# The ternary product computed straight into token rows, and the mixing matmul and the end of the conv thread moved to later steps

**Trace summary.** How to read it: one execution, slowest core, us unless ns; L and a number is a source line. 1 busy time by engine, 2 the same in 40 slices (tenths; PEclk the granted TensorE clock), 3 DMA queues, 4 the chain that set the end, 5 groups by cost and what they waited for, 6 DMA issues and landing times.

```text
span 2583.0 us, 53943 instructions
## 1 busy us (share of the span) xinstructions
PE 2273.5 (88%) x21540; PEld 1769.7 (69%) x21540; DVE 1819.6 (70%) x4601; ACT 1447.3 (56%) x3347; POOL 604.7 (23%) x931
## 2 busy tenths in 40 slices
PE   1556999998999999899999989999999999999988
PEld 1345777776777777677777777777777777776766
DVE  5766777768767776876777687667767766766644
ACT  3644655556555555656555565655556555555644
POOL 0111222222122222312223231222223122222202
PEclk9757898998989899898989989898998989899979
DMA  4310000000000000000000000000000000000000
GB/s 160 123 36 10 20 19 11 10 20 20 20 20 20 11 10 20 20 20 20 20 11 10 20 20 19 20 19 11 10 20 20 20 20 19 11 1 11 2 10 10
DMA packets 83114, 57.47 MB, mean 22 GB/s; under 512 B 67888, under 2 KB 67888, under 8 KB 80944
## 3 DMA queue, kind: packets, MB, share of 16 engines
q1 hardware_dynamic: 82864, 54.02, 7.5%
HBM read 35.14 MB, written 18.87 MB: 21 GB/s over the span
## 4 chain that ended last, share of the span: by engine, by line
PE 65%; DVE 19%; ACT 5%; POOL 2%; issue 2%; DVEq 0%; POOLq 0%; ACTq 0%
PE banks L500 42%; PE banks L584 3%; PE banks L568 3%; DVE ln_stats_a L1194 3%; PE banks L511 3%; PE banks L599 3%; PE banks L595 2%; PE banks L553 2%; PE banks L574 2%; PE banks L545 2%; ACT after_attention_a L1150 2%; ACT work_a L974 1%; PE banks L652 1%; DVE tokens_b L1235 1%; DVE ln_stats_b L1194 1%
## 5 line engine op out<-in xcount | busy, mean ns | idle before, releaser
L500 PE MATMUL banks<-region_b,hi_w 128*128 128x288 f16 x2048 | 381.0, 287 | 0.0
L900 POOL TENSOR_TENSOR region_b<-qT_b,region_b 128x288 f16<-128x288 f32 x256 | 219.9, 863 | 570.2 <-ACT region_b L1117 570.1
L500 PE MATMUL banks<-xT_hi_b,hi_w 128*128 128x288 f16 x1024 | 310.1, 303 | 1.0 <-DVE xT_lo_b L1223 1.0
L500 PE MATMUL banks<-xT_lo_b,hi_w 128*128 128x288 f16 x1024 | 309.5, 302 | 0.0
L500 PE MATMUL banks<-xT_hi_b,lo_w 128*128 128x288 f16 x1024 | 308.8, 302 | 0.0
L500 PE MATMUL banks<-region_b,lo_w 128*128 128x288 f16 x1024 | 293.3, 286 | 0.0
L500 PEld LDWEIGHTS banks<-region_b,hi_w 128*128 128x128 f16 x2048 | 201.3, 98 | 49.9
L1098 ACT ACTIVATE h_steps<-banks,descale 128x288 int16<-128x288 f32 x256 | 128.0, 500 | 136.7 <-PE banks L500 136.7
L1269 DVE TENSOR_REDUCE row_max_b<-banks 72x16 f32<-72x576 f32 x128 | 95.5, 746 | 133.4 <-PE banks L553 132.0
L838 POOL TENSOR_TENSOR work_a<-kvT_a,pair 128x288 f32<-128x288 f32 x128 | 93.8, 738 | 359.7 <-PE banks L584 218.2
L1367 DVE TENSOR_SCALAR tokens_ab<-h_steps 128x288 f32<-128x288 int16 x256 | 93.6, 366 | 72.8 <-ACT h_steps L1098 72.3
(11 more groups left out here) (296 smaller groups left out, 6559.0 us busy)
## 6 DMA issues: line engine op xcount, KB each, us to landing
kvT_a<-conv_out SPq DMA_DIRECT2D x64, 144.0 KB, 3.5
out_tokens<-region_b SPq DMA_DIRECT2D x16, 576.0 KB, 3.8
after_attention_a<-in_x SPq DMA_DIRECT2D x13, 576.0 KB, 3.9
conv_out<-after_attention_a SPq DMA_DIRECT2D x13, 576.0 KB, 2.9
region_b<-in_w SPq DMA_DIRECT2D x6, 1024.0 KB, 4.8
region_b<-in_q SPq DMA_DIRECT2D x2, 1024.0 KB, 5.4
lo_w<-in_o SPq DMA_DIRECT2D x2, 1024.0 KB, 9.5
lo_w<-in_w SPq DMA_DIRECT2D x2, 1024.0 KB, 4.8
```

The lines of the kernel that those rows point to most:

```text
L500: r = mm(dst, wp[:, c, cols], xp[:, c, :], start=(c == 0 and k == 0), stop=(c == chunks - 1 and k == 2))
L900: pool.tensor_tensor(al[:, g, :], hs[:, g % FB, :], ah[:, g, :], ALU.subtract).then_inc(al_ok.sem, 1)
```

**Old kernel.**

- time, median of 3 runs: 2584.24 us (2584.20 to 2584.82)
- profiled execution, its own time: 2584.76 us
- profiled execution, span: 2583.0 us
- granted TensorE clock, mean of the span: 0.907
- TensorE matmuls busy: 2273.5 us, 88%
- VectorE busy: 1819.6 us, 70%
- ScalarE busy: 1447.3 us, 56%
- GpSimd busy: 604.7 us, 23%
- chain that ended last: PE 65%, DVE 19%, ACT 5%, POOL 2%, issue 2%

**Reference program.**

```python
# x: (128, 512, 6, 6). _gn: 32 groups of channels; _ln_t: LayerNorm over channels
def _L2_ffn_ref(x, weight):
    w_scale = jnp.maximum(jnp.mean(jnp.abs(weight)), 1e-06)
    w_quant = jnp.clip(_ste_round(weight / w_scale), -1.0, 1.0)
    a_scale = jnp.clip(jnp.max(jnp.abs(x), axis=-1, keepdims=True), 1e-08, None)
    x_quant = jnp.clip(_ste_round(x * (Q_MAX / a_scale)), -Q_MAX, Q_MAX)
    y = jnp.einsum('bsi,oi->bso', x_quant, w_quant)
    y = y * (w_scale * (a_scale / Q_MAX))
    return y
...
    x = x + _L0_conv_ref(_gn(x), ...)   # pooled 3x3 cells, squeeze-excite over 32 heads, upsampled sigmoid gate
    x = x + _L1_conv_ref(_gn(x), ...)   # the same with other parameters
    t = _to_tokens(x)                   # (128, 36, 512)
    t = t + _L2_attn_ref(_ln_t(t), L2_attn_Wq, L2_attn_Wk, L2_attn_Wv, L2_attn_Wo)   # 16 heads, causal
    t = t + _L2_ffn_ref(_ln_t(t), L2_ffn_weight)                                    # ternary weight, rows rounded to 8 bits
    t = t + _L3_attn_ref(_ln_t(t), ...)                                             # 32 heads over 8 groups, with biases
    t = t + _L3_ffn_ref(_ln_t(t), L3_ffn_W1, L3_ffn_W2)                             # 512 -> 2048 -> 512, rounded, gelu
    x = _from_tokens(t, x)
```

**Modification.** The ternary product is written with 96 tokens as the stationary operand and the weights (512 columns) as the moving one, so that it leaves rows of tokens in PSUM: 12 matmuls of 96x512. VectorE's residual addition reads these banks directly; ScalarE's four evictions and the 12 transposes of this product are left out. The weight scale is multiplied into the 96x3 row peaks by one more VectorE instruction.

The conv thread has 45 steps instead of 41. In the new thread the first mixing matmul is in step 14 and the second in step 35, the features still in step 8 and now in step 29. Its last 4 steps run near the start of the next body (after 1, 3, 5 and 6 steps of A), the other 41 in the later half as before; the order strings are new, and all engines have the same one now. The store of the output is issued ahead of that of the conv result. The strings of the first body and of the prologue are changed in the same way and are left out here, as are those of the other engines: the new ones equal the one shown.

```diff
-        ln_chain = {n: sig(f"ln_chain_{n}", 2 + (4 if n == 1 else 0)) for n in ("in", 1, 3)}
+        ln_chain = {n: sig(f"ln_chain_{n}", 2 + (5 if n == 1 else 0)) for n in ("in", 1, 3)}
...
-        MIX_AFTER = 5
+        MIX_AFTER = 7
+        LATE_CONV = 4
         CONV_STEPS = 31 + 2 * MIX_AFTER
...
         LOOP = {
             'pe': (
-                'BBBBABBBABABABABABABABABABABABBABBABABBAABABABABABABBABBACAB'
-                'BBBACABACBACBCACAACCCCBCCACCABBCCBBCBCBABCCCCBCACCBCCCCABCCCA'
-                'ACBCBBCBACCBCCBCBCBACBA'),
+                'BBBBABBBCABACABACBABCABABABABABABBABBABABBBAABABABABABABBABB'
+                'ACAABBBBCACABABACABACCBACCCACBCBCCBCCCBBCBACBCBCACCCCBCCCCAB'
+                'AACBBCBCBCACBCCBCBCCCCBACBA'),
...
-            for which in set(order):
+            for which in set(order) - {"S"}:
                 assert next(threads[which], None) is None, which
+
+        def steady_conv(order, early, rest):
+
+            kept = []
+            for which in order:
+                if which == "C":
+                    kept.append("S" if (early if kept.count("S") + kept.count("-") < LATE_CONV else rest) else "-")
+                else:
+                    kept.append(which)
+            return "".join(kept).replace("-", "")
...
+            convs = (None for i in range(3, NG) for _ in conv(i, steady))
             for i in range(NG - 3):
                 begin(f"both{i}", i)
-                run(LOOP[name], A=stage_a(i + 1, True), B=stage_b(i), C=conv(i + 3, steady))
+                run(steady_conv(LOOP[name], i > 0, True), A=stage_a(i + 1, True), B=stage_b(i), S=convs)
             begin("late", NG - 3)
-            run(BOTH[name], A=stage_a(NG - 2, True), B=stage_b(NG - 3))
+            run(steady_conv(LOOP[name], True, False), A=stage_a(NG - 2, True), B=stage_b(NG - 3), S=convs)
+            assert next(convs, 0) == 0
...
@@ TensorE, stage_a @@
-                    for o in range(KC):
-                        b = take(i, ("y", 1, o), y_ok[1], o + 1)
+                    for t in range(NT):
+                        b = take(i, ("yT", 1, t), res_ok[1], t + 1)
                         for c in range(KC):
-                            r = mm(banks[:, b, 0:T], tern[:, c, o * P:(o + 1) * P], sa.xh[:, c, :],
+                            r = mm(banks[0:TT, b, 0:C], sa.xh[:, c, t * TT:(t + 1) * TT], tern[:, c, :],
                                    start=(c == 0), stop=(c == KC - 1))
-                        r.then_inc(y_mm[1].sem, 1)
-                    yield
-                    back_to_rows(i, 1)
+                        r.then_inc(yT_mm[1].sem, 1)
+                    yield
                     yield
                     yield from hand_over(rows_in, i, ahead)
...
@@ SyncE @@
                     conv_in(i + 3, steady)
+                    store(i)
                     conv_out(i + 3, steady)
-                    store(i)
...
@@ ScalarE, stage_a @@
                     yield from steps(3)
-                    for o in range(KC):
-                        leave_one(i, 1, o, tsc[:, 2:3], None)
                     yield
...
@@ VectorE, layer_norm @@
                         ch.link(dve, i, v.reciprocal(ainv[:, :], amax[:, :]))
+                        if i == 0:
+
+                            dve.wait_ge(w_scale, 5)
+                        ch.mark(v.tensor_scalar(amax[:, :], amax[:, :], tsc[0:TT, 2:3], None, ALU.mult))
                         ch.link(dve, i, v.tensor_scalar(ainv[:, :], ainv[:, :], 127.0, None, ALU.mult))
```

More of the change, by code:

```diff
@@ L374, in build @@
         EARLY = (
-            'CCCCCCWCCCCCCCCWCCCCCCWCCCCCCCCWCCCCCWCCCCCCCC')
+            'CCCCCCWCCCCCCCCCCWCCCCCCWCCCCCCCCCWCCCCCCWCCCCCCCC')
         FIRST = {
             'pe': (
-                'WWACAWCCAWCCAWCACCCWCAWCCCAWCCAAWCCACCWCCCACACWAWCAWWACWCCCW'
-                'CACWACAWCACACCACDCADCDDCACADDDDDDADDADDADDDDDDADDADDDDDDADAD'
-                'AAAADDADDDDADDADDADAAA'),
+                'WWACAWCCAWCCAWCACCCWCCAWCCCCACCAWCACACWCWCCCACACWAWCCACWACCW'
+                'CCCCCCWCWCCACCWACAWAAADADDDCACAADDDDDDDAADDDDDDADDDADADADDAD'
+                'ADDDDDDDDDAADDADDDDADDADDADAAA'),
             'act': (
-                'WACAWWCCAWCCAWCACCCWCAWCCCAWCCAAWCCACCWCCCACACWAWCAWWACWCCCW'
-                'CACWACAWCACACCACDCADCDDCACADDDDDDADDADDADDDDDDADDADDDDDDADAD'
-                'AAAADDADDDDADDADDADAAA'),
+                'WWACAWCCAWCCAWCACCCWCCAWCCCCACCAWCACACWCWCCCACACWAWCCACWACCW'
+                'CCCCCCWCWCCACCWACAWAAADADDDCACAADDDDDDDAADDDDDDADDDADADADDAD'
+                'ADDDDDDDDDAADDADDDDADDADDADAAA'),
             'dve': (
-                'WACAWWCCAWCCAWCACCCWCAWCCCAWCCAAWCCACCWCCCACACWAWCAWWACWCCCW'
-                'CACWACAWCACACCACDCADCDDCACADDDDDDADDADDADDDDDDADDADDDDDDADAD'
-                'AAAADDADDDDADDADDADAAA'),
+                'WWACAWCCAWCCAWCACCCWCCAWCCCCACCAWCACACWCWCCCACACWAWCCACWACCW'
+                'CCCCCCWCWCCACCWACAWAAADADDDCACAADDDDDDDAADDDDDDADDDADADADDAD'
+                'ADDDDDDDDDAADDADDDDADDADDADAAA'),
             'pool': (
-                'WACAWWCCAWCCAWCACCCWCAWCCCAWCCAAWCCACCWCCCACACWAWCAWWACWCCCW'
-                'CACWACAWCACACCACDCADCDDCACADDDDDDADDADDADDDDDDADDADDDDDDADAD'
-                'AAAADDADDDDADDADDADAAA'),
+                'WWACAWCCAWCCAWCACCCWCCAWCCCCACCAWCACACWCWCCCACACWAWCCACWACCW'
+                'CCCCCCWCWCCACCWACAWAAADADDDCACAADDDDDDDAADDDDDDADDDADADADDAD'
+                'ADDDDDDDDDAADDADDDDADDADDADAAA'),
             'sp': (
-                'WACAWWCCAWCCAWCACCCWCAWCCCAWCCAAWCCACCWCCCACACWAWCAWWACWCCCW'
-                'CACWACAWCACACCACDCADCDDCACADDDDDDADDADDADDDDDDADDADDDDDDADAD'
-                'AAAADDADDDDADDADDADAAA'),
+                'WWACAWCCAWCCAWCACCCWCCAWCCCCACCAWCACACWCWCCCACACWAWCCACWACCW'
+                'CCCCCCWCWCCACCWACAWAAADADDDCACAADDDDDDDAADDDDDDADDDADADADDAD'
+                'ADDDDDDDDDAADDADDDDADDADDADAAA'),
         }
@@ L399, in build @@
             'pe': (
-                'BBBBABBBABABABABABABABABABABABBABBABABBAABABABABABABBABBACAB'
-                'BBBACABACBACBCACAACCCCBCACCABBCCBBCBCBABCCCCBCACCBCCCCABCCCA'
-                'ACBCBBCBACCBCCBCBCBACBA'),
+                'BBBBABBBCABACABACBABCABABABABABABBABBABABBBAABABABABABABBABB'
+                'ACAABBBBCACABABACABACCBACCCACBCBCCBCCCBBCBACBCBCACCCCBCCCCAB'
+                'AACBBCBCBCACBCCBCBCCCCBACBA'),
             'act': (
-                'BBBBABBBABABABABABABABABABABABBABBABABBAABABABABABABBABBCAAB'
-                'BBBACABCABACCBCAAACCCCBCCACBABCCBBCBBCABCCCCBCCACBCCCCBACCCC'
-                'AABCBBCBCACBCCBCBCBACBA'),
+                'BBBBABBBCABACABACBABCABABABABABABBABBABABBBAABABABABABABBABB'
+                'ACAABBBBCACABABACABACCBACCCACBCBCCBCCCBBCBACBCBCACCCCBCCCCAB'
+                'AACBBCBCBCACBCCBCBCCCCBACBA'),
             'dve': (
-                'BBBBABBBABABABABABABABABABABABBABBABABBAABABABABABABBBABCAAB'
-                'BBBBCAACABACBCCAAACCCCBCCACBABCCBBCBBCABCCCCBCCACBCCCCBACCCC'
-                'AABCBBCBCACBCCBCBCBACBA'),
+                'BBBBABBBCABACABACBABCABABABABABABBABBABABBBAABABABABABABBABB'
+                'ACAABBBBCACABABACABACCBACCCACBCBCCBCCCBBCBACBCBCACCCCBCCCCAB'
+                'AACBBCBCBCACBCCBCBCCCCBACBA'),
             'pool': (
-                'BBBBABBBABABABABABABABABABABABBABBABABBAABABABABABABBABBCAAB'
-                'BBBACABCABACCBCAAACCCCBCCACBABCCBBCBBCABCCCCBCCACBCCCCBACCCC'
-                'AABCBBCBCACBCCBCBCBACBA'),
+                'BBBBABBBCABACABACBABCABABABABABABBABBABABBBAABABABABABABBABB'
+                'ACAABBBBCACABABACABACCBACCCACBCBCCBCCCBBCBACBCBCACCCCBCCCCAB'
+                'AACBBCBCBCACBCCBCBCCCCBACBA'),
         }
```

**Predicted.** The prediction took TensorE to set the pace in the steady bodies, its largest wait being the mixing matmul's for GpSimd's features. It summed 70 + 20 + 15 - 15 = 90 us less, giving 2494 us, between 2455 and 2550.

**Outcome.** New time over old: 1.0132, so slower.

| | before | after |
|---|---|---|
| time, median of 4 runs each | 2584.53 us | 2619.06 us (2617.49 to 2620.25) |
| ratio after / before, 95% interval | | 1.0132 [1.0115, 1.0150] |
| span of the profiled execution | 2583.0 us | 2615.8 us |
| granted TensorE clock, mean | 0.907 | 0.908 |
| TensorE matmuls busy | 2273.5 us | 2252.8 us |

A forecast was written before the change was run, and what follows sets the result against it.

The forecast's parts named there:

- The later mixing matmul meets features that come at their old time, so nine tenths of its wait go, 70 us: Steady bodies: mixing matmul placed later, three TensorE steps of B where one stood; about 70 of 78.2 us wait goes.
- The ternary product saves 0.9 us of TensorE a group, 15 us in all: Ternary product: 3.7 us a group becomes about 2.8, so TensorE gains 0.9 us a group, 15 us over 16.
- The clock behind the wait costs 20 us more, which are got back: Behind the mixing wait: lowered granted clock, payable part 1.5 us a body, about 20 us over 13 bodies.
- The way to slower: the conv thread's last steps delay VectorE at the start of each body, 2600 us: Body start: conv's last steps delay VectorE, TensorE waits 8 us a body more, loses clock; 2600 us; slower given 0.05.
- The 15 us set aside for work that VectorE now meets: 15 us given back for VectorE work meeting the gelu or next body's attention, and for the longer prologue.

**Why the prediction was wrong.**

The prediction said 2494 us, faster; the kernel takes 2619.06 us, 1.32% [1.15%, 1.50%] slower. The main cause is the place of four conv steps in the new order of the work: the squares on ScalarE stand behind the layer norm's normalising step, and the variance on VectorE and the features on GpSimd behind the row-peak step. The chain from the mean to the features takes 12.1 instead of 4.9 us, and TensorE's first mixing matmul of each body waits 7.07 instead of 4.98 us although it stands later. Brought alone into the kernel before, this place makes it 2628.77 us where it took 2581.51 beside it, and its steady body 153.6 instead of 150.2 us; with the four steps put back ahead, the changed kernel takes 2574.90 us and its body 150.2 us. Which of the four are needed for the loss is only partly known: with the squares alone put back ahead the changed kernel took 2619.11 us.

Point by point:

- **"The later mixing matmul meets features that come at their old time, so nine tenths of its wait go, 70 us": this step failed, twice.** First, only the distance on TensorE was counted. The strings of the other engines were changed with it, and they make the features later by more than TensorE's distance makes up: the waits rose from 78.2 to 128.3 us. It could be read from the strings: in ScalarE's old string the squares' letter stood between A's steps 29 and 30, in the new one behind step 32, the normalising, 2.21 us of ScalarE; the variance's letter moved behind the row peak, 1.75 us of VectorE. In the second layer GpSimd's features moved behind the layer norm's inverse root, and that wait went from 1.04 to 2.80 us a body; with the first layer's four steps put back ahead it stayed at 2.80, so the mixing waits came down to 48.4 us and not to the 8 of the prediction. Second, the wait isn't worth its length. With the first mixing matmul alone two steps of B later in the kernel before, the mixing waits fell by 38 us, and the kernel took 2588.71 us, ratio 1.0027 [1.0017, 1.0037]: 49.1 us came back as waits of the ternary product for VectorE's quantised rows. VectorE was busy 4.86 of 5 us right behind this wait before, which was a hint of it.
- **"The ternary product saves 0.9 us of TensorE a group, 15 us in all": the engine's time was right, its worth was not.** Twelve matmuls take 2.83 us in the changed kernel, and 2.8 was estimated. The estimate was helped by its input: it scaled 0.133 us a matmul, which one group at full clock shows (16 in 2.12 us), while the mean of 35.6/256 is 0.139, from which it would have been 2.97 us. With the product alone changed TensorE was busy 19.7 us less. But the kernel took 2580.12 instead of 2583.83 us beside it, ratio 0.9987 [0.9978, 0.9997]: the second mixing wait grew from 1.04 to 2.35 us a body, since the features' time is set by other engines and TensorE only comes to them sooner. The steady body stayed at 150.2 us; what was gained lies mostly at the kernel's end, 3.4 us.
- **"The clock behind the wait costs 20 us more, which are got back": the link was right, but nothing was got back, since the wait stayed.** The mean granted clock was 0.907 before and 0.908 after. In the changed kernel it was 0.50 from 1099 to 1109 us, in the later part of a wait of 7.07 us and behind it. With the four steps put back ahead, the mean granted clock of the span rose from 0.908 to 0.929. The Trainium skill says in "TensorE: Matmul & The Clock Gate", section "HAM oscillation — how this bites in real kernels", that an idle gap that is long enough makes the next work start at half clock, once for each turn of a loop; the trace agrees, with the clock at 0.50 in the 3 us behind this wait in all 13 bodies, and at 1.00 there in all 13 of the kernel with the four steps ahead, where the wait is 0.92 us.
- **"The way to slower: the conv thread's last steps delay VectorE at the start of each body, 2600 us": the sign came out, but by another path, so by luck, and the loss was 35 us where this way had 16.** At the start of the body the waits of attention stayed small (26.5 and 14.6 us over 13 bodies, against 25.6 and 25.4 us before). The loss is in the second half, at the mixing matmul. The last four conv steps in the next body, put at no cost, are also in the kernel of 2574.90 us, whose body is as short as before.
- **The 15 us set aside for work that VectorE now meets: far too small.** With the wait gone from the changed kernel, 3.85 and 1.29 us a body of new waits appeared, 67 us over 13 bodies, though not all of this was lost time.

What isn't settled: why 5.3 us more of one wait a body, in the kernel before with the four steps behind, makes the body 3.4 us longer, as much as in the changed kernel, whose mixing waits grew by 3.9 us a body. And at the end of the kernel, behind the last steady body, the changed kernel gains 12.2 us, of which the product alone shows 3.4 us and the schedule alone 9.0 us. What of the schedule does it wasn't tried.

**What to carry to other kernels.**

When work is moved in fixed orders of several engines, follow the whole chain that a consumer waits for through the order of each engine, and ask at every link what now stands ahead of it; the distance on the consumer's engine is only one end of it. Before a wait of the busiest engine is counted at its length, look whether the engines that release its next waits have time to spare: here VectorE was busy 4.86 of the 5 us behind a wait of 4.98 us, and moving the consumer only moved the wait.

**What the hardware showed.**

The mean length of the steady body came out at one of two values and nothing between, though single bodies differ, in the kernel before from 148.6 to 152.1 us. Measured from the first body's second mixing matmul to the last one's, over 12 bodies; the waits are the sum of those that the profile names for TensorE in that stretch:

| kernel | body, mean us | waits, us a body | granted clock |
|---|---|---|---|
| before | 150.2 | 10.8 | 0.93 |
| ternary product alone | 150.2 | 12.0 | 0.93 |
| mixing two steps later | 150.2 | 12.3 | 0.94 |
| changed, conv steps ahead | 150.2 | 14.0 | 0.95 |
| changed, old product | 153.6 | 13.3 | 0.92 |
| changed | 153.6 | 15.3 | 0.92 |
| before, conv steps behind | 153.6 | 16.0 | 0.92 |
| changed, squares ahead | 153.6 | 16.1 | 0.92 |

With the product alone, 0.87 us less work a body gave nothing; with the four steps moved, 3.4 us came at once. Within each group, what one kernel waits more it gets back in work saved and in granted clock. Why the length holds to these two values wasn't tried; it warns that a small saving in such a loop may show nothing.

GpSimd's small operations took longer beside a busy VectorE. The scaling of a 128x2 tile took 0.20 us in the kernel before in all 26 places, and 1.23 us in the first layer of the changed one (1101.45 to 1102.68 us), where VectorE ran these at the same time:

```profile
1100.58 1.08 DVE L1346 TENSOR_SCALAR work_a<-work_a 96x512 f32<-96x512 f32 x3
1101.59 0.29 DVE L1381 TENSOR_SCALAR tokens_ab<-h_steps 128x288 f32<-128x288 int16 x1
1101.81 0.44 DVE L1388 SCALAR_TENSOR_TENSOR qT_b<-qT_b,h_steps 128x288 f32<-128x288 f32 x1
1102.18 0.44 DVE L1396 SCALAR_TENSOR_TENSOR qT_b<-qT_b,tokens_ab 128x288 f32<-128x288 f32 x1
```

In the second layer of the same kernel, where VectorE is idle for 1.57 us, it took 0.20 us, and with the four steps put back ahead 0.20 us in both layers. The three operations of GpSimd in the chain took 1.03 + 1.23 + 0.57 = 2.83 us after and 0.69 + 0.20 + 0.25 = 1.14 us before, so 1.7 us of the 7.2 by which the chain grew lie here. They aren't needed for the loss: with the four steps behind in the kernel before, the three took 1.14 us and the body 153.6. The Trainium skill says in "SBUF — State Buffer", section "🔬 SBUF: two separate sides", that VectorE and GpSimd share a pair of ports, which a GpSimd operation, or a VectorE operation in a two-port mode or with two SBUF inputs, holds for the whole instruction while the other is blocked. The durations fit that, as L1388 and L1396 have two inputs and the scaling ends 0.06 us behind L1396; which VectorE operation held it up isn't shown.
